# Moving image 1's early products into image 0's weight chain, and repacking the side work of deform

## The edit

In `work_order()`, chunks 0 and 1 of image 1's `ke` and `c1` and chunk 0 of its `em1` move from the tap loop into image 0's weight chain, and what is left of part B is spread over 54 taps, not 63. Image 1's `diag` and first `rows` and `weights` move behind `x1_norm`. `keep_clock` (products whose result is not used) is called with 30 and 18, without a wait, where it was called with 14 (after a wait) and 5. `EARLY` goes from 3 to 2: two chunks of image 1's taps run beside the offset convolution, and five run in deform. Image 1's chain in deform is placed at other steps, its offset convolution with two of its taps in one place. The clearing of `R_of[n]` waits for the norm.

```diff
--- before.py
+++ after.py
@@ -176,7 +176,8 @@
 PAIR_ADDED = (3, 5)
 ADDS = TAPS - 1 - len(PAIR_FIRST)
 
-EARLY = 3
+EARLY = 2
+BESIDE_OFF = 3
 FINISH = CHUNKS
 
 ACT_CUTS = CHUNKS - EARLY
@@ -216,13 +217,15 @@
         out += turn
 
 
-    out += [("w_moments", 0), ("w_mean", 0), ("w_var", 0), ("w_scale", 0), ("diag", 0, 0), ("rows", 0, 0), ("diag", 0, 1)]
-    out += [("weights", 0, 0), ("rows", 0, 1), ("diag", 0, 2), ("weights", 0, 1), ("rows", 0, 2), ("weights", 0, 2)]
+    k = ke(1, 0) + ke(1, 1)
+    out += [("w_moments", 0), *k[0:4], ("w_mean", 0), ("w_var", 0), ("w_scale", 0), ("diag", 0, 0), *c1(1, 0), *k[4:6]]
+    out += [("rows", 0, 0), ("diag", 0, 1), ("weights", 0, 0), *k[6:8], ("rows", 0, 1), ("diag", 0, 2), ("weights", 0, 1)]
+    out += [*c1(1, 1), ("rows", 0, 2), ("weights", 0, 2), *em1(1, 0), ("h_low", 1, 0)]
 
 
     rest = []
-    for s in range(CHUNKS + 2):
-        conv, mixed = s < CHUNKS, 1 <= s <= CHUNKS
+    for s in range(2, CHUNKS + 2):
+        conv, mixed = s < CHUNKS, s <= CHUNKS
         rest += ke(1, s)[:1] if conv else []
         rest += [("w_stats", 1, s - 3)] if s >= 3 else []
         rest += ke(1, s)[1:2] if conv else []
@@ -230,7 +233,7 @@
         rest += ke(1, s)[2:] if conv else []
         rest += [("h_low", 1, s - 1)] if mixed else []
         rest += c1(1, s) if conv else []
-        rest += [("em2", 1, s - 2)] if s >= 2 else []
+        rest += [("em2", 1, s - 2)]
     cost = {"ke": 4, "em1": 4, "c1": 2, "em2": 2}
     total = sum(cost.get(stage[0], 0) for stage in rest)
     spent = 0
@@ -239,18 +242,18 @@
         out += tap(0, c, p)
         if p == TAPS - 1:
             out += [("y_relu", 0, c - 1)] if c else []
-        while rest and spent * CHUNKS * TAPS <= u * total:
+        while rest and spent * (CHUNKS - 1) * TAPS <= u * total:
             spent += cost.get(rest[0][0], 0)
             out += [rest.pop(0)]
     out += [*rest, ("w_stats", 1, CHUNKS - 1)]
 
 
     out += [("w_moments", 1), ("w_mean", 1), ("y_relu", 0, CHUNKS - 1), ("gap", 0), ("w_var", 1), ("hidden", 0), ("w_scale", 1)]
-    out += [("logits", 0), ("exp", 0), ("diag", 1, 0), ("att", 0), ("keep_clock", 14, CHUNKS - 3), ("diag", 1, 1), ("diag", 1, 2)]
+    out += [("logits", 0), ("exp", 0), ("att", 0), ("keep_clock", 30)]
     out += [("x1_sum", 0, i) for i in range(CHUNKS + 2)]
-    out += [("x1_moments", 0), ("x1_mean", 0), ("keep_clock", 5), ("rows", 1, 0), ("x1_scale", 0), ("r_clear", 0)]
+    out += [("x1_moments", 0), ("x1_mean", 0), ("keep_clock", 18), ("x1_scale", 0)]
     out += [("x1_norm", 0, i) for i in range(NORM_PIECES)]
-    out += [("weights", 1, 0)]
+    out += [("r_clear", 0), ("diag", 1, 0), ("diag", 1, 1), ("diag", 1, 2)]
 
 
     early = []
@@ -261,10 +264,11 @@
     for u in range(steps):
         i, t = divmod(u, TAPS)
         out += [("off", 0, i, t)]
-        if u < 2:
-            out += [("rows", 1, u + 1), ("weights", 1, u + 1)]
+        if u < BESIDE_OFF:
+            out += [("rows", 1, u), ("weights", 1, u)]
         else:
-            out += early[(u - 2) * len(early) // (steps - 2):(u - 1) * len(early) // (steps - 2)]
+            beside_off = steps - BESIDE_OFF
+            out += early[(u - BESIDE_OFF) * len(early) // beside_off:(u + 1 - BESIDE_OFF) * len(early) // beside_off]
         if t == TAPS - 1:
             out += [("off_split", 0, i)]
 
@@ -280,29 +284,30 @@
             at(c - EARLY, p, *tap(1, c, p))
         at(c - EARLY, 5, ("y_relu", 1, c - 1))
     done = CHUNKS - EARLY
-    at(done, 3, ("y_relu", 1, CHUNKS - 1))
-    at(done, 5, ("gap", 1))
-    at(done, 8, ("hidden", 1))
-    at(done + 1, 1, ("logits", 1), ("exp", 1))
-    at(done + 1, 2, ("att", 1))
+    at(done, 1, ("y_relu", 1, CHUNKS - 1))
+    at(done, 3, ("gap", 1))
+    at(done, 4, ("hidden", 1))
+    at(done, 5, ("logits", 1), ("exp", 1))
+    at(done, 7, ("att", 1))
     for i in range(CHUNKS + 2):
-        at(done + 1 + (2 * i + 3) // TAPS, (2 * i + 3) % TAPS, ("x1_sum", 1, i))
-    at(done + 3, 2, ("x1_moments", 1))
-    at(done + 3, 3, ("x1_mean", 1))
-    at(done + 3, 4, ("x1_scale", 1), ("r_clear", 1))
+        at(done + (i + TAPS - 1) // TAPS, (i + TAPS - 1) % TAPS, ("x1_sum", 1, i))
+    at(done + 1, 8, ("x1_moments", 1))
+    at(done + 2, 0, ("x1_mean", 1))
+    at(done + 2, 1, ("x1_scale", 1))
     for i in range(NORM_PIECES):
-        at(done + 3, 5, ("x1_norm", 1, i))
-    for t in range(TAPS):
-        at(done + 3 + (t + 6) // TAPS, (t + 6) % TAPS, ("off", 1, 0, t))
-    at(done + 4, 5, ("off_split", 1, 0))
-    for t in range(TAPS):
-        at(done + 4 + (t + 8) // TAPS, (t + 8) % TAPS, ("off", 1, 1, t))
-    at(done + 5, 7, ("off_split", 1, 1))
-    at(done + 4, 7, ("off_reach", 1, 0))
-    at(done + 6, 0, ("off_reach", 1, 1))
-    at(done + 6, 2, ("far_most",))
-    at(done + 6, 4, ("far",))
-    at(done + 6, 6, ("far_flag",))
+        at(done + 2, 2, ("x1_norm", 1, i))
+    at(done + 2, 3, ("r_clear", 1))
+    for u in range(len(OFF_ROUNDS) * TAPS):
+        i, t = divmod(u, TAPS)
+        later = 3 + u // 2 + i
+        at(done + 2 + later // TAPS, later % TAPS, ("off", 1, i, t))
+    at(done + 2, 8, ("off_split", 1, 0))
+    at(done + 3, 5, ("off_split", 1, 1))
+    at(done + 3, 3, ("off_reach", 1, 0))
+    at(done + 3, 8, ("off_reach", 1, 1))
+    at(done + 4, 2, ("far_most",))
+    at(done + 4, 4, ("far",))
+    at(done + 4, 6, ("far_flag",))
     at(TILES + 2, 2, ("d_moments", 0))
     at(TILES + 2, 4, ("d_mean", 0))
     at(TILES + 2, 5, ("d_scale", 0))
@@ -345,7 +350,7 @@
     def ring(use):
 
 
-        free = CHUNKS - EARLY <= step < CHUNKS - EARLY + 3 or step > CHUNKS - EARLY + 6
+        free = CHUNKS - EARLY <= step < CHUNKS - EARLY + 2 or step > CHUNKS - EARLY + 3
         banks = (4, 5, 7) if free and use[0] == "sample" else (4, 5)
         b = min((b for b in banks if b not in held), key=lambda b: taken.get(b, -1))
         take(use, b)
@@ -844,7 +849,7 @@
 
             def clear_offsets(n):
 
-                pool.wait_ge(x1_moments_ready.sem, n + 1)
+                pool.wait_ge(xp1_ready.sem, xp1_ready.value(n + 1, 0))
                 pool.memset(R_of[n][0:3 * REP, :], 0.0).then_inc(r_cleared.sem, 1)
 
             def x1_first(n, i):
@@ -1484,12 +1489,8 @@
                     else:
                         pe.wait_ge(slot_read.sem, SLOT[(kind, *at)] + 1)
 
-            def keep_clock(times, chunks=0):
-
-
-                if chunks:
-
-                    pe.wait_ge(x1_ready.sem, x1_ready.value(0, chunks))
+            def keep_clock(times):
+
                 for _ in range(times):
                     mm(bank[0][:, 0:C], pair_avg[:], pair_avg[:], start=True, stop=True)
```

## The computation

```python
x = x + L0(_gn(x))      # GroupNorm over 32 groups, then a dynamic convolution branch
x = x + L1(_gn(x))      # GroupNorm, then a deformable 3x3 convolution branch
# L0, for x of 128 channels and 56x56 pixels
k = relu(bn(conv3x3(x, ke_w, groups=8)))
qk = stack([x, k], axis=2).reshape(B, 2 * C, H, W)
w = relu(bn(conv1x1(qk, em1_w, groups=2)))
w = gn(conv1x1(w, em2_w, groups=2) + em2_bias)      # 9 tap weights for each of 16 channel groups
v = bn(conv1x1(x, c1_w, groups=2))
y = relu(bn(sum over the 9 taps of shift(v, tap) * repeat(w[tap], 8)))
a = softmax(se2(relu(se1(mean(y + k)))))            # 2 weights for each channel
return y * a[0] + k * a[1]
# L1
offset = conv3x3(x, offset_w) + offset_b            # (dy, dx) for each of 9 taps
out = sum over taps of def_w[tap] @ bilinear_sample(x, offset[tap])
return relu(gn(out) * gn_gamma + gn_beta)
```

## Baseline

| | |
|---|---|
| time before, median of 3 | 577.02 us (576.84 to 577.74) |
| profiled execution, its own time | 575.89 us |
| span of the profiled core | 574.1 us |
| TensorE busy | 486.4 us (85%) |
| VectorE busy | 363.2 us (63%) |
| ScalarE busy | 346.9 us (60%) |
| GpSimd busy | 190.4 us (33%) |
| share of the chain that ended last | PE 57%, ACT 15%, DVE 14%, issue 8% |
| stage 153.50 to 188.90 us: TensorE, VectorE busy | 15.50, 31.91 us |
| stage 252.00 to 288.00 us (early deform): TensorE, ScalarE busy | 34.51, 31.04 us |
| stage 450.00 to 497.00 us (late deform): TensorE, ScalarE busy | 44.02, 43.98 us |

### Its profile

How to read it: one execution, slowest core, us unless ns; L and a number is a source line. 1 busy time by engine, 2 the same in 40 slices (tenths; PEclk the granted TensorE clock), 3 DMA queues, 4 the chain that set the end, 5 groups by cost and what they waited for, 6 DMA issues and landing times.

```text
span 574.1 us, 7803 instructions; the slowest of 8 cores (571.2 to 574.1 us)
## 1 busy us (share of the span) xinstructions
PE 486.4 (85%) x2454; PEld 305.6 (53%) x2454; DVE 363.2 (63%) x815; ACT 346.9 (60%) x805; POOL 190.4 (33%) x404
## 2 busy tenths in 40 slices
PE   0499949999925798789999897999999999999990
PEld 0343314555514244457777674554676767877760
DVE  3402475798989688876766985454666666667504
ACT  1255501524431014998898985775998899999733
POOL 1000003666645068543652543031122343321000
PEclk9999968999966899899999998999999999999996
DMA  8766610514000000000000000000000002000003
GB/s 193 196 143 155 153 26 1 132 43 114 27 5 0 4 8 10 7 2 2 0 1 1 2 1 3 1 14 2 10 1 0 2 2 112 2 1 1 1 0 116
DMA packets 10405, 21.44 MB, mean 37 GB/s; under 512 B 3189, under 2 KB 5257, under 8 KB 10232
## 3 DMA queue, kind: packets, MB, share of 16 engines
q1 hardware_dynamic: 10360, 20.89, 14.1%
HBM read 5.27 MB, written 3.21 MB: 15 GB/s over the span
## 4 chain that ended last, share of the span: by engine, by line
PE 57%; ACT 15%; DVE 14%; issue 8%; SPq 3%; DMA 2%; POOL 1%; ACTq 0%; POOLq 0%; DVEq 0%
PE pair L1591 10%; PE pair L1602 8%; PE pair L1522 6%; PE pair L1575 6%; PE pair L1630 6%; ACT pair L993 5%; PE pair L1558 5%; PE pair L1559 4%; ACT S L997 3%; ACT sampled L971 3%; PE pair L1613 3%; PE pair L1494 2%; DVE S L1340 2%; DVE S L1330 2%; DMA x<-in_x 2%
## 5 line engine op out<-in xcount | busy, mean ns | idle before, releaser
L993 ACT ACTIVATE pair<-pair 121x560 f32<-121x560 f32 (+1 forms) x180 | 124.0, 689 | 35.2 <-PE pair L1630 34.9
L1330 DVE SCALAR_TENSOR_TENSOR S<-pair,S 121x280 f32<-121x280 f32 (+1 forms) x180 | 86.7, 482 | 74.2 <-ACT S L997 73.0
L1591 PE MATMUL pair<-S,gT 121*128 121x225 f32 (+3 forms) x416 | 132.0, 401 | 0.8 <-DVE S L1340 0.5
L1602 PE MATMUL pair<-sampled,def_w 128*128 128x280 f32 (+2 forms) x378 | 123.5, 415 | 0.7 <-ACT sampled L971 0.7
L1221 DVE SCALAR_TENSOR_TENSOR xp<-pair,gw,vp 128x448 f32<-128x448 f32 x119 | 78.3, 679 | 23.6 <-PE pair L1559 22.7
L971 ACT ACTIVATE sampled<-pair 128x225 f32<-128x225 f32 (+2 forms) x208 | 83.8, 404 | 15.4 <-PE pair L1591 14.3
L997 ACT ACTIVATE S<-pair 121x280 f32<-121x280 f32 (+1 forms) x180 | 78.7, 437 | 0.1
L1602 PEld LDWEIGHTS pair<-sampled,def_w 128*128 128x128 f32 x378 | 69.6, 190 | 13.8 <-issue 1.5
L1591 PEld LDWEIGHTS pair<-S,gT 121*128 121x128 f32 x416 | 67.6, 191 | 13.4 <-ACT sampled L971 3.4
L827 POOL TENSOR_TENSOR y_im<-y_im,xp 128x448 f32<-128x448 f32 x42 | 44.9, 1069 | 52.0 <-DVE xp L1227 47.4
L827 POOL TENSOR_TENSOR xp<-xp 128x448 f32<-128x448 f32 x42 | 45.4, 1081 | 39.6 <-DVE xp L1227 35.6
(11 more groups left out here) (155 smaller groups left out, 659.9 us busy)
## 6 DMA issues: line engine op xcount, KB each, us to landing
stage<-xp SPq DMA_DIRECT2D x48, 130.2 KB, 2.4
stage<-xp SPq DMA_DIRECT2D x72, 72.2 KB, 2.1
x<-in_x SPq DMA_DIRECT2D x2, 896.0 KB, 7.5
out<-d_im SPq DMA_DIRECT2D x1, 1568.0 KB, 5.2
x<-in_x SPq DMA_DIRECT2D x2, 672.0 KB, 9.2
out<-vp SPq DMA_DIRECT2D x3, 448.0 KB, 3.6
def_w<-in_def_w SPq DMA_DIRECT2D x1, 576.0 KB
sel<-in_sel SPq DMA_DIRECT2D x1, 429.6 KB
```

What stands on the lines that cost most here:

```text
L993: nc.scalar.activation(both, both, ACT.Abs).then_inc(ax_ready.sem, 1)
L1330: nc.vector.scalar_tensor_tensor(to, bank[2 * (q % 2) + 1][0:SRC, 0:columns(q // TAPS)], -1.0, to, ALU.add, ALU.mult).then_inc(p_ready.sem, 1)
L1591: mm(bank[BANKS["sample", i, k][0][0]][:, 0:nt * SIZE[b] * SIZE[j]], gT[:, j, :], s_of(i)[:, t0:t0 + nt, :, START[j]:START[j] + SIZE[j]], ...
L1602: last = mm(bank[BANKS["conv", i, p][0][0]][:, 0:n], def_w[:, t, :], samples_of(i)[:, t, at:at + n], start=t == 0, stop=t == TAPS - 1)
```

## Measured

Run time went down by 0.74%.

The changed kernel takes 573.45 us (median of 5 runs, 571.8 to 574.68) against 577.59 us before (5 runs, 576.84 to 577.93) in the same measurement. The ratio is 0.9926, with a 95% interval of 0.9902 to 0.9949: faster by 4.1 us, where 11.5 us were forecast. The time lies outside the forecast range, on the slow side.

The account below looks back on a forecast made before the run. TensorE was taken to set the pace in the tap loop (66.97 of 67 us busy) and to be nearly full in the offset convolution and deform. Sum: 577.0 - 8 - 5 - 1.5 + 3 = 565.5 us, range 560 to 571.5.

Parts of the forecast that it names:

- The front, up to image 1's weight statistics: Image 0's weight chain and tap loop: 8.3 us of products move into TensorE's idle places; 9 us won, less 1 us.
- The stage of the chains: Before image 0's offset convolution: 3.05 us of diagonals leave VectorE's chain, clock keeping stops waiting, about 2 us less; 5 us won.
- The offset stage: Image 0's offset convolution: nine fewer taps at about 0.4 us, but taps start later behind the diagonals; 1.5 us won.
- the wait for the diagonals: In the offset convolution: diagonals come back behind the norm, so taps beside it start later, about 8 us into it.
- The added taps in deform: Deform takes the nine taps into steps where TensorE is busy 34.51 of 36 us; about 3 us lost, some hidden.
- packing image 1's chain ends nothing earlier by itself: In deform: packing image 1's chain was claimed to end nothing earlier by itself, and got no term in the sum.
- the only harm I named: Slow-side case: packed offset convolution stalls ScalarE in deform; with inserted rows holding the weight chain, over 15 us back, 580 us.

## Afterwards

### Why the prediction was wrong

565.5 us were forecast, 11.5 less than 577.0, and 4.1 us were won. The main cause is that image 1's chain was packed into consecutive places of deform: seven pieces of its sum x + branch fell into one band, VectorE became the limit there, and that band took 21.8 us where it took 14.7 (on the slowest core of each trace). With these pieces put apart again, and the rest of the chain later with them, the kernel took 565.45 us, not 573.45. The sum of the prediction gave the packing no price. Ahead of deform 14.5 us were forecast and 13.1 won, but that is luck: each of the three stages there was off, and the misses nearly cancel. (A band is one `step` of deform, counted from 0. The times of stages below are medians over the eight cores unless said otherwise.)

**The front, up to image 1's weight statistics: forecast 8 us, was 11.8.** The step said that eight microseconds of image 1's products leave a tap loop bound by TensorE for a weight chain in which it idles. That held, and more. The weight chain was not held up by the inserted products but got shorter: its three pairs of products over 384 columns, 1.62 to 1.65 us each before, take 0.88 to 0.91 us, for the granted clock in that stretch is 1.00 where it was 0.75, and the taps start 2.0 us earlier. The other 9.8 us came as reasoned: less in the loop, and no em1, em2 and statistics behind it. The Trainium skill's page "TensorE: Matmul & The Clock Gate", in Part 1 (The HAM clock gate), says that the array's clock follows how busy TensorE has been; by that rule filled idle places pay twice, and the trace agrees. I had counted only the first half.

**The stage of the chains, from there to the start of image 0's offset convolution: forecast 5 us won, 2.1 lost.** The step said that three microseconds of diagonals on VectorE leave the path, and that a run of clock-keeping products of 5.52 us, no longer held by a wait, puts 2 us less on it. Both were on the printed chain, and neither was worth its length. With the diagonals gone, the sum starts no sooner after image 1's statistics (10.3 us, 9.5 before), since GpSimd's additions of the last taps, at 1.07 us each until 154.2 us, hold the attention. Behind the attention too the 3.05 us of diagonals were worth only 1.1: ScalarE's scaling (0.68 us) and GpSimd's first addition (1.15) now stand there ahead of VectorE's sum, which starts 2.0 us after the attention, on the slowest core, and started 3.1 after it. And the old clock keeping had run beside VectorE's own sums, which ended only 0.2 us before it: from the start of the sum to the mean it is 11.75 us on the slowest core, 11.40 before. The new run of 36 instructions is the one on the path. Timeline of the changed kernel there (start, us, engine, line):

```profile
173.74 6.60 PE L1495 MATMUL pair<-pair_avg 128*128 128x128 f32 x36
...
175.69 1.70 ACT L923 ACTIVATE xp<-x,shift,rstd 128x1568 f32<-128x1568 f32 x1 [12.06 <-DVE shift L1291]
175.69 1.10 DVE L1298 TENSOR_SCALAR xp<-x,rstd,shift 128x1568 f32<-128x1568 f32 x1
...
177.44 2.77 POOL L853 MEMSET R<- 96x3136 bf16 x1 [2.04 <-ACT xp L923]
...
180.27 0.96 PE L1576 MATMUL pair<-xp,off_w 128*32 128x448 f32 x8
```

ScalarE ends the norm at 177.4 us and VectorE at 176.8, yet the offset convolution starts at 180.27, when the clock keeping is over. With 12 instructions in place of 36 the convolution started 2.0 us earlier, but at the lower clock, and by the start of deform 0.3 us were left.

**The offset stage, forecast 1.5 us, was 3.4.** With nine taps fewer beside it, it went from 33.8 to 30.4 us: nine taps at 0.4 us are 3.6, so what I had set against them for the wait for the diagonals hardly came.

**The added taps in deform, forecast 3 us, were 3.3.** Band 4 went from 13.4 to 16.7 us.

**The step that failed most: "packing image 1's chain ends nothing earlier by itself", and no cost in the sum.** The cost of this packing is the main cause of the small gain: 13.1 us were won before deform, and its bands 4 to 9 took 11.1 us longer, 3.3 of them for the added taps and 6.8 in band 6 alone. With the nine places of the sum x + branch put apart again, and the rest of that chain eight places later, the kernel took 565.45 us against the changed kernel's 573.45; with the packing alone put into the kernel before, that one went from 576.95 to 582.51 us; and with three early chunks and image 1's chain in deform where it was before, the changed kernel took 563.65 us. I had weighed TensorE and ScalarE in deform and never VectorE, and the only harm I named was in the packed offset convolution, whose three bands took 68.1 us where they took 67.4 (slowest cores, as for the lengths of bands from here on). One piece of the sum costs VectorE 0.68 us and its statistics 0.62, seven of them 9.1 us. They fell into band 6, where there had been five, and whose other work on VectorE is some 9 us (8.82 in band 4 of the kernel before, which holds neither sums nor taps). Neighbouring instructions overlap a little, so the plain sum is too high (for five pieces it would give 15.3 us, and VectorE was busy 13.99), but with seven it is clearly more than the 14.7 us that the band took before: VectorE was busy 20.30 us, the band took 21.8, and TensorE, busy 14.93 us, waited for VectorE. Two things made it worse than the bare lengths.

First, GpSimd. Its half of the same sum runs at the same time, and VectorE's instructions stretch where they meet it. VectorE and then GpSimd in that band of the changed kernel (start, us, engine, line):

```profile
321.28 0.29 DVE L1345 TENSOR_SCALAR S<-S 121x280 f32<-121x280 f32 x1
321.49 1.62 DVE L1275 SCALAR_TENSOR_TENSOR x<-k_im,att,x 128x448 f32<-128x448 f32 x1
...
326.12 1.23 DVE L1345 TENSOR_SCALAR S<-S 121x280 f32<-121x280 f32 x1
```

```profile
321.50 1.14 POOL L858 TENSOR_TENSOR x<-x,y_im 128x448 f32<-128x448 f32 x1 [0.19 <-ACT y_im L961]
...
326.07 1.13 POOL L858 TENSOR_TENSOR x<-x,y_im 128x448 f32<-128x448 f32 x1 [1.51 <-ACT y_im L961]
```

The same TENSOR_SCALAR takes 0.29 us alone and 1.23 beside GpSimd's addition, ending 0.15 us after it; the sum takes 1.62 us beside one and 0.675 in the median. The Trainium skill's page "SBUF — State Buffer", in "Who interferes with whom", says that a VectorE instruction with two SBUF inputs contends with a GpSimd instruction that reads, and that in a two-port mode whichever of the two issues first has the shared ports for its whole instruction while the other is blocked; the trace agrees with it, for the one of 1.23 us begins 0.05 us after GpSimd's addition and ends behind it.

Second, the clock. In the stall TensorE's granted clock falls, and on seven of the eight cores it is below 1.00 in the two bands behind as well. On core 5, the slowest, bands 6 to 8 took 21.80, 23.30 and 26.20 us at clocks of 0.92, 0.93 and 0.93. Core 0 of the same execution was spared the later losses; windows of its bands 6 to 8 (stretch, length, busy us of PE, PEld, DVE, ACT, POOL, then PEclk):

```profile
309.10:329.30 20.20, 15.00 (x69) 10.84 (x67) 18.73 (x36) 15.41 (x39) 12.17 (x20) 0.92 0.00 1
329.30:351.60 22.30, 21.09 (x142) 11.89 (x141) 13.46 (x36) 13.37 (x32) 7.06 (x15) 1.00 0.01 3
351.60:376.10 24.50, 21.80 (x123) 11.89 (x121) 10.88 (x23) 15.72 (x33) 5.86 (x17) 1.00 0.03 8
```

20.2, 22.3 and 24.5 us, and the clock is back at 1.00 in the last two. Core 0 ends at 566.3 us and core 5 at 572.9; 4.3 us of these 6.6 lie in the three bands, 1.6 ahead of band 6. Bands 6 to 9 take 79.1 us with the sums spread out (clock 1.00), 85.5 on core 0 and 89.8 on the median core: about 6.4 us for VectorE's crowding with its first loss of clock, and 4.3 for what the other cores lose beyond core 0, 1.6 of it in band 6 and 2.7 in bands 7 and 8. How much of the 6.4 is the first loss alone was not parted.

**A gain that the sum did not hold.** The change also lets GpSimd's clearing of R wait for the norm, and the prediction gave that nothing. In the kernel before, the clearing of image 1's R ran in band 7 ahead of VectorE's half of the norm; TensorE waited 2.60 us for that half and its clock fell. With the clearing behind the norm, and all else in deform as before, TensorE waited 0.60 us and the band took 16.5 us, not 20.0, on every core. This is read from the two traces, not from a run that moves the clearing alone. In the changed kernel too the clearing stands behind that norm.

### What to carry to other kernels

When a chain is packed into a loop to end sooner, count the instructions per pass on every engine, not on the one that bounds the loop today: VectorE was at 14 of 14.7 us in the fullest band, and seven pieces of the sum in place of five turned it into the limit. A chain that nobody waits for gains nothing by being packed: here its pieces at every second place, and later, cost 8 us less than one at each place. And in the stage of the chains an engine's length on the printed chain was only an upper bound of what its removal won: look which other engine would have released the same step a moment earlier.

### What the runs showed of the hardware

Work put into idle places of TensorE kept the clock up for the chain around it (1.00 against 0.75, and its products 0.9 against 1.62 us). VectorE's half of the norm of x took 1.10 us in the changed kernel and 3.21 before, for the same 128x1568 instruction: before, GpSimd's memset of 2.71 us ran beside it, and the change puts that behind the norm. In deform the same memset stretched a TENSOR_SCALAR of 0.29 us to 2.29. Timeline of the kernel before:

```profile
185.19 2.71 POOL L848 MEMSET R<- 96x3136 bf16 x1
...
185.53 3.21 DVE L1293 TENSOR_SCALAR xp<-x,rstd,shift 128x1568 f32<-128x1568 f32 x1
```

Core 0 and core 5 of one execution of the changed kernel ended 6.6 us apart, 4.3 of them from three bands in which the clock fell at different places; with the change made ahead of deform only, and no such stall, bands 6 to 9 take 78.4 us on each of the eight cores, which end within 0.8 us (560.1 to 560.9). That spread is the smallest of its four executions; the others have 3.1 to 3.9 us, and the changed kernel's five have 3.3 to 6.6.
